# Graph network, pass 2: order of the one-hots, kind of the first dense group, and size of the output parts

### What is the reference?

```python
# layer 0: messages * gates summed per destination, update MLP, two layer norms -> x
deg  = segment_sum(ew, col)                     # edge weights and self loops
dinv = where(deg > 0, rsqrt(deg), 0)
h    = x @ W
out  = segment_sum(h[row] * (dinv[row] * ew * dinv[col])[:, None], col) + b
x    = layernorm(x + out)
```

### What does the change do?

The dense kinds are taken in the order P, B, P, B, P instead of B, P, B, P, P, so the first dense group is a stored one and its first 45 chunks are summed at the end of pass 1. The counts stay: 24 stored, 16 built. The buffers of the two parities change places. Gathered groups are dealt out anew: none in turns 0 and 1, two in a turn with a built group, one in a turn with a stored group, one more in turns 12, 22 and 32, and the last two at the end. On VectorE the one-hots of the next built group stand ahead of the output blocks, not behind them. Output blocks are finished three at a time (17 parts instead of 25). Two waits of VectorE and TensorE for the end of pass 1 move to later places.

```diff
-KINDS = "BPBPP"
+KINDS = "PBPBP"
+FIRST_BUILT = KINDS.index("B")
+NONE_YET = (0, 1)
+ONE_MORE = (12, 22, 32)
...
-    ends = DENSE[1:] + [MIXED]
-    turns = [[g for g in range(d + 1, e)] + [d] for d, e in zip(DENSE, ends)] + [list(range(MIXED, NG))]
+    turns, taken = [], 0
+    for q, d in enumerate(DENSE):
+        n = 0 if q in NONE_YET else (2 if KIND[q] == "B" else 1) + (q in ONE_MORE)
+        turns.append(GATHERED[taken:taken + n] + [d])
+        taken += n
+    turns.append(GATHERED[taken:])
...
-    for b in [0] + list(range(1, NB, 2)):
-        n = 1 if b == 0 else 2
+    for b in [0] + list(range(1, NB, 3)):
+        n = 1 if b == 0 else 3
...
-        unit_b = [a[:, 0:TG * CELLS] for a in (wide, edges_1)]
+        unit_b = [a[:, 0:TG * CELLS] for a in (edges_1, wide)]
...
-        agg_t = sb("agg_t", [ND, 2 * P])
+        agg_t = sb("agg_t", [ND, 3 * P])
...
-        y = sb("y", [P, 2, ND])
+        y = sb("y", [P, 3, ND])
...
# SyncE, end of pass 1
-                load(1)
+                load(0)
...
# TensorE, sums of a dense group
                 if d == 0 and chunks[0] == 0:
-                    pe.wait_ge(s_xs, NB)
-                    pe.wait_ge(s_xstc, NB)
+                    pe.wait_ge(s_xs, NB - LAST)
+                    pe.wait_ge(s_cellc, TG // 2)
...
# TensorE, end of pass 1
                 for k in range(TG // 2):
-                    cells2(0, k)
+                    cells2(FIRST_BUILT, k)
                 block1b(NB - LAST - 1)
+                dense_sums(0, range(0, NB - LAST))
...
# TensorE, pass 2
+                    elif q == 0:
+                        pe.wait_ge(s_xs, NB)
+                        dense_sums(0, range(NB - LAST, NB))
...
# VectorE
-            dve.wait_ge(s_xstc, NB)
...
                     for g in turn:
                         if g not in DENSE:
                             gathered2(GATHERED.index(g), g)
+                    if q + 1 < NTURN and KIND[q + 1] == "B" and q + 1 != FIRST_BUILT:
+                        for m in range(2):
+                            dense2(q + 1, m)
                     for b, n, ready, _ in PARTS:
                         if ready == q - 1:
                             block2(list(range(b, b + n)))
-                    if q + 1 < NTURN and KIND[q + 1] == "B":
-                        for m in range(2):
-                            dense2(q + 1, m)
...
+                            if q == 0:
+                                dve.wait_ge(s_xstc, NB)
                             dve.wait_ge(s_win3, PLACE[turn[-1]] + 1)
```

More of the change, by code:

```diff
@@ L620, in cells2, with dense_sums @@
                 mm.then_inc(s_cells, 1)
+            def dense_sums(d, chunks):
+                if d == 0 and chunks[0] == 0:
+                    pe.wait_ge(s_xs, NB - LAST)
+                    pe.wait_ge(s_cellc, TG // 2)
+                if chunks[0] == 0:
+                    wait(pe, s_rowsumc, d - 1)
+                    if KIND[d] == "B":
+                        wait(pe, s_rowsumc, d)
+                        pe.wait_ge(s_cellc, TG * (BUILT.index(d) + 1))
+                    else:
+                        pe.wait_ge(s_loaded[d % 2], 16 * sum(e % 2 == d % 2 for e in STORED if e <= d))
+                for c in chunks:
+                    if KIND[d] == "B":
+                        mm = nc.tensor.matmul(ps_bt[0:TW, 0:ND], unit_b[d % 2][:, TW * c:TW * (c + 1)], x_nat[:, c, :],
+                                              start=(c == 0), stop=(c == NB - 1))
+                    else:
+                        mm = nc.tensor.matmul(raw_sums(d), x_nat[:, c, :],
+                                              unit_b[d % 2].rearrange("p (k x) -> p k x", k=TG)[:, :, WD * c:WD * (c + 1)],
+                                              start=(c == 0), stop=(c == NB - 1))
+                if chunks[-1] == NB - 1:
+                    mm.then_inc(s_rowsum, 1)
             def close1():
@@ L665, in dense_cells @@
             def dense_cells(d):
-                for k in range(TG // 2 if d == 0 else 0, TG):
+                first = TG // 2 if d == FIRST_BUILT else 0
+                for k in range(first, TG):
                     cells2(d, k)
-                    if k == 0:
+                    if k == first:
                         turn_over(d - 1)
-                    if k == 1:
+                    if k == first + 1:
                         place_sums(d - 1)
@@ L678, in outputs @@
                         block2(b, n)
-            def dense_sums(d, chunks):
-                if d == 0 and chunks[0] == 0:
-                    pe.wait_ge(s_xs, NB)
-                    pe.wait_ge(s_xstc, NB)
[L684 to L700, removed]
             def turn_over(d):
@@ L883, in dense2 @@
                     wait(act, s_rowsum, d - 1)
-                    for k in range(TG // 2 if d == 0 else 0, TG):
+                    first = TG // 2 if d == FIRST_BUILT else 0
+                    for k in range(first, TG):
                         cells2(d, k)
-                        if k == 0:
+                        if k == first:
                             turned(d - 1)
-                        if k == 3:
+                        if k == max(first, 3):
                             outputs(d - 1)
@@ L891, in dense2 @@
                 else:
-                    turned(d - 1)
-                    outputs(d - 1)
+                    if d > 0:
+                        turned(d - 1)
+                        outputs(d - 1)
                     act.wait_ge(s_rowsum, d + 1)
@@ L1206, in end1 @@
                 close1(True)
-                dense2(0, 0)
+                dense2(FIRST_BUILT, 0)
                 last = list(range(NB - LAST, NB))
@@ L1211, in _ @@
             run_pass(dve, step1, lambda b: block1a(b, False), ahead=True, even=LAG + 1, end=end1, close=close1, finish=finish1)
-            dve.wait_ge(s_xstc, NB)
             def step2(k, v, easy, b):
                 g, u = SLOTS * k + v, v % 2
+                if isinstance(g, int) and g == 0:
+                    dve.wait_ge(s_xstc, NB)
                 one_hot(hot[u], dst_rel[:, ds(TG * g, TG)])
@@ L1243, in usual2 @@
             def usual2():
-                dense2(0, 1)
+                dense2(FIRST_BUILT, 1)
                 for q, turn in enumerate(TURNS2):
```

### What does the profiler show before the change?

The page is one execution under the profiler, slowest core; times in us unless marked ns, Lnnn a source line. Parts: engine busy times, 40 slices in busy tenths (PEclk is TensorE's granted clock), DMA queues, the critical chain, the costliest instruction groups (busy, mean ns, idle before and its releaser), DMA issues.

```text
span 1696.1 us, 31802 instructions
## 1 busy us (share of the span) xinstructions
PE 1443.6 (85%) x11180; PEld 1276.3 (75%) x11181; DVE 1163.2 (69%) x3297; ACT 560.7 (33%) x993; POOL 1178.4 (69%) x1257
## 2 busy tenths in 40 slices
PE   3527999999999999999998883898989989898986
PEld 2416878778887787877877772797978879797976
DVE  5314988998898898898888874454545564554544
ACT  1103545454554554554454441111111111211110
POOL 7776777777777777777777724777777777767620
PEclk9768999999999999999999996999999999999987
DMA  3423434444444443444434431344343444443421
GB/s 108 120 64 122 129 115 131 120 125 124 119 132 118 127 131 115 131 128 117 131 113 129 115 137 32 100 162 142 121 159 104 161 150 135 139 153 102 155 75 67
DMA packets 80039, 205.94 MB, mean 121 GB/s; under 512 B 39325, under 2 KB 40893, under 8 KB 76703
## 3 DMA queue, kind: packets, MB, share of 16 engines
q1 hardware_dynamic: 28688, 127.68, 19.9%
q0 software_dynamic: 39808, 61.22, 16.7%
q10 hardware_dynamic: 11376, 14.90, 3.0%
HBM read 139.91 MB, written 63.80 MB: 120 GB/s over the span
## 4 chain that ended last, share of the span: by engine, by line
PE 40%; DVE 32%; DVEq 14%; issue 7%; POOL 2%; DMA 2%; another core or an unknown queue 2%; ACT 1%; ACTq 0%; POOLq 0%
PE ps_bt L693 8%; DVE shared L1123 7%; PE ps_xt L696 5%; PE ps_hid L696 5%; PE ps_win L721 4%; PE ps_xt L618 4%; PE ps_hid L618 4%; DVE logit L1112 3%; DVE edges L1088 3%; DVEq L1111 3%; DVE shared L1119 3%; PE ps_hid L539 3%; POOL rows L423 2%; DVEq L1035 2%
## 5 line engine op out<-in xcount | busy, mean ns | idle before, releaser
L423 POOL DMA_INDIRECT rows<-in_x_nat,idx x782 | 740.6, 947 | 244.0 <-issue 236.8
L423 POOL DMA_INDIRECT rows<-x1s_table,idx x462 | 435.9, 944 | 201.8 <-issue 138.0
L539 PE MATMUL ps_hid<-w,edges 128*128 128x192 f32 x1568 | 326.5, 332 | 0.0
L539 PEld LDWEIGHTS ps_hid<-w,edges 128*128 128x128 f32 x1568 | 273.5, 195 | 14.5 <-issue 1.7
L1123 DVE TENSOR_TENSOR shared<-cell,ps_fix 128x1200 f32<-128x1200 f32 (+1 forms) x128 | 218.3, 1706 | 0.0
L772 ACT ACTIVATE edges<-ps_hid 128x768 f32<-128x768 f32 x196 | 158.9, 811 | 172.6 <-PE ps_hid L539 171.7
L1265 DVE TENSOR_TENSOR acc<-acc,ps_win 96x80 f32 x98 | 23.0, 234 | 242.7 <-PE ps_win L712 227.4
L486 PE MATMUL ps_win<-hot,edges 128*98 128x80 f32 x1568 | 155.9, 254 | 29.0 <-DVE acc L1037 28.8
L486 PEld LDWEIGHTS ps_win<-hot,edges 128*98 128x98 f32 x1568 | 148.1, 170 | 41.2 <-DVE edges L1088 39.0
L513 PE MATMUL ps_xt<-ident,rows 128*96 128x128 f32 x784 | 107.7, 282 | 72.9 <-ACT shared L812 39.4
L513 PEld LDWEIGHTS ps_xt<-ident,rows 128*96 128x96 f32 x784 | 88.1, 130 | 88.5 <-ACT shared L812 49.5
(11 more groups left out here) (157 smaller groups left out, 2296.5 us busy)
## 6 DMA issues: line engine op xcount, KB each, us to landing
b_table<-shared SPq DMA_DIRECT2D x96, 600.0 KB, 3.4
edges<-b_table SPq DMA_DIRECT2D x12, 2400.0 KB
wide<-b_table SPq DMA_DIRECT2D x12, 2400.0 KB
rows<-in_x_nat,idx POOLq DMA_INDIRECT x782
edges<-in_edge_t ACTq DMA_DIRECT2D x96, 128.0 KB
rows<-x1s_table,idx POOLq DMA_INDIRECT x462, 2.5
wide<-in_x_t SPq DMA_DIRECT2D x1, 2376.5 KB
out_nodes<-y SPq DMA_DIRECT2D x49, 48.0 KB
```

What stands on the lines that cost most here:

```text
L423: nc.gpsimd.indirect_dma_start(out=rows[slot][:, k, :], out_offset=None, in_=table, in_offset=bass.IndirectOffsetOnAxis(ap=idx[:, TG * g + ...
L539: mm = nc.tensor.matmul(ps_hid[j][:, HC * q:HC * (q + 1)], feat[u][:, P * m:P * (m + 1)], w1[:, :], start=False, stop=(q == 1))
```

### How fast was the old version?

| | before |
|---|---|
| time, median of 3 runs (lowest to highest) | 1703.13 us (1698.9 to 1704.04) |
| the profiled execution: its time / its span | 1697.87 us / 1696.1 us |
| busy: TensorE / VectorE / GpSimd / ScalarE | 1443.6 / 1163.2 / 1178.4 / 560.7 us |
| last rows of `x1s_table` in memory | 1032.6 us |
| sums of the first dense group end on TensorE | 1065.5 us |
| sums of the last dense group end on TensorE | 1674.9 us |
| busy TensorE in 1020 to 1040 / 1040 to 1060 us | 4.90 / 10.17 us |
| granted TensorE clock in the same stretches | 0.58 / 0.74 |

### Did it help?

The kernel now needs 3.6% less time.

| | before | after |
|---|---|---|
| time, median (lowest to highest) | 1703.59 us (1698.9 to 1704.42) | 1641.41 us (1636.99 to 1642.84) |
| the profiled execution: its span | 1696.1 us | 1639.6 us |
| sums of the first dense group end on TensorE | 1065.5 us | 1036.3 us |
| sums of the second dense group end on TensorE | | 1051.1 us |
| sums of the last dense group end on TensorE | 1674.9 us | 1616.9 us |

The ratio is 0.9636, 95% interval 0.9611 to 0.9661: 3.6% faster, or 62 us on a kernel of 1700 us. (The traced execution of the kernel before was one of its quicker ones, so the spans differ by 56.5 us only.) The time lies inside the forecast range, near its lower end.

What follows compares the result with a forecast made beforehand. TensorE was taken to set the pace in pass 2, with GpSimd's gathers capping the gain. Terms 55 + 20 - 30 = 45 us faster gave 1657 us, range 1636 to 1676 us.

Steps and rivals of the forecast that it cites:

- 55.1 us of waits at the cells: Pass 2, first cells of built groups: TensorE's 31.5 + 23.6 us of waits for VectorE's one-hots, nearly all expected to go.
- Output blocks three at a time: VectorE in pass 2: three blocks take near 6.6 us, between the dense one-hots and the next turn's two gathered one-hots.
- The sum 55 + 20 - 30: Whole kernel: waits removed at the cells plus work moved ahead at the hand-over, less new waits, gives 45 us gained.
- Give-back of 30 us at the gathered sums: Pass 2: TensorE waits about 4 us in six or seven turns, 1 us in a few others, together 30 us.
- 20 us at the hand-over: Between the passes: TensorE works from about 1030 us, groups 0 and 1 done near 1052 us, 20 us moved ahead.
- The cap by GpSimd's gathers: Pass 2: gathers end at 1607 us at the earliest, a tail of some 20 us follows, not under about 1630 us.
- The strongest way to slower: Pass 2: pushed-back accumulations stall TensorE 5 us per built turn, 2 us per stored; about 1755 us; slower 0.04.

### Why the prediction came out as it did

The kernel became 62 us faster (1703.6 to 1641.4 us); 45 were forecast. The two traced executions, from which the terms are taken, differ by 56.5 us (spans of 1696.1 and 1639.6 us): the one of the kernel before was 5.7 us quicker than that kernel's median, and no trace shows where a median execution spends these.

The main cause of the measured gain is that TensorE waits less for VectorE around the costly turns. A costly turn holds a stored dense group (its matrix loaded from memory), and into it falls an output part (two or three output blocks that VectorE finishes together) while VectorE must also make the one-hots of a built group (its matrix made on the spot) for the next turn. From the end of the first built group's sums to the last dense sums TensorE's waits for VectorE's one-hots fell from 48.7 to 15.5 us, the cells (the matmuls that make the matrix of a built group) ran less often at the slow clock (158.5 to 143.9 us), and the gathered sums (the matmuls over rows that GpSimd fetched) more often (7.9 us longer). That stretch is 38 us shorter for the same work. The second cause is the hand-over between the passes, 20 us. The end of the kernel is 1.5 us longer. Differences between kernels below are taken from their ratios to the kernel before, timed beside each; plain times against the changed kernel differ by about 2 us less, as the kernel before took 1703.6 us beside it and 1700.2 to 1700.5 us beside the others.

- **TensorE sets the pace, and its 55.1 us of waits at the cells go with the order of the one-hots.** Right for 48.9 us: with that order alone, on the kernel before, these waits fell to 6.2 us. The long one that stayed, 5.9 us, is in the hand-over, where no output part falls; in the kernel before it took 6.1 us and ended at 1036.4 us, ahead of the 1065.5 us from which the forecast counted its gain of 20 us. So the forecast counted these 6 us twice, in the 55 and in the 20. After what the order gives back, it is worth 25 to 30 us: with the order alone the kernel took 1670.2 us, 30 us faster than before, and with the order alone put back 1664.6 us, 25 us slower than the changed kernel.
- **Output blocks three at a time were counted only as a cost ("near 6.6 us").** This step failed. Three blocks took 5.9 us where two took 5.5, since most of it is a chain of small dependent operations. And with parts of two put back the kernel took 1670.3 us, 31 us slower. The reason is where the parts fall: with two, ten of the costly turns, with three, five. In three of the ten the wait was not for VectorE's one-hots: ScalarE's copies of the cells stood behind a copy for the next output part. With parts of three and the one-hots first, but the dense kinds and the gathered groups dealt to the turns as before, there are 15, and the kernel took 1705.8 us, slower than before. So the size of the parts paid only together with the new kinds and deal.
- **The sum 55 + 20 - 30 priced the waits at the cells at their own length.** This is the largest term that was missing. After a wait of 6.4 us the granted clock was 0.50 (1.2 GHz) for the next 2.4 us. Behind the hand-over the cells took 158.5 us before and 143.9 us after, 14.6 us that no wait shows. The Trainium skill describes the same in "TensorE: Matmul & The Clock Gate", section "HAM oscillation — how this bites in real kernels": waits that come back each round let the array restart at half rate each time. The trace agrees: behind each of the nine long waits the first four matmuls took 2.37 us, where undisturbed ones take 1.2 us.
- **Give-back of 30 us at the gathered sums, in six or seven turns and a few smaller ones.** The mechanism was right, the size nearly: five turns with waits of 14.5 us, three more of 0.3 us, and 7.9 us of slow clock, 23 us. A last wait of 4.4 us lies behind the last dense sums, where the kernel before waited for other things; that end is 1.5 us longer in all.
- **20 us at the hand-over.** Right. The forecast point was 1052 us for the end of the second dense group, and it came at 1051.1 us. Against 1065.5 us that is 14.4 us, with a stored group more (8.5 us) and two gathered groups less (2.7 us) done by then: 20.2 us. Summing nothing before the border took 1648.8 us, so the early sums are 7 to 9 us of it. With the hand-over and the new deal, but the one-hots behind the blocks and parts of two, the kernel took 1702.5 us, no gain: it has ten of the costly turns and not eight, and the cells behind each wait lost 2.6 us and not 1.9.
- **The cap by GpSimd's gathers, not under 1630 us.** The floor of the gathers was right and was reached: they ran through, with 0.6 us of waits for accumulations instead of 18.0, and ended at 1606.5 us, where 1607 was forecast as the earliest. The tail behind them was 33 us and not 20. The last gathered sums began at 1622.7 us and waited for one-hots, not for rows.

With the terms as measured, waits 48.7 + slow cells 14.6 - give-back 23.4 + hand-over 20.2 - end 1.5 = 58.6 us, 2 us over the 56.5 us of the spans. That the forecast of 45 us came as near as it did is in part luck: counting 6 us twice made up for a part of the 15 us of slow clock that were left out and of the 5 us by which the give-back was set too high.

The strongest way to slower, stalls of TensorE behind the pushed-back blocks and accumulations, is real: the kernel with 15 of the costly turns waited 44.8 us for gathered one-hots, which stand behind them, and was 36 us slower than the one with eight. The changed kernel has too few of them for it to win.

### What carries over to other kernels?

When engines walk one static list of turns, list for each turn what the helper engine must do and how long the leading engine gives it, and count the turns that overflow. A change of order sets the price of such a turn; a change of batch size or deal sets their number, so judge them together. Price a wait of TensorE at its length plus the slower matmuls behind it: here 6.1 us of wait at the cells cost 1.9 us more (2.6 us in the kernels with the new deal), and 2.5 us at the gathered sums 1.4 us more. And look at each wait before you add it to a gain elsewhere: one of nine lay in the stretch whose gain was already counted.

### What did the runs show of the hardware?

- Waits as short as 2.5 us were followed by matmuls below full clock (0.62 over the next 4.33 us; 32 gathered matmuls in 4.33 us, not 2.70). The price did not follow the length: in the changed kernel 32 such matmuls took 4.5 us behind a wait of 2.2 us and 3.2 us behind one of 2.8 us.
- ScalarE kept its program order: a copy of the cells stood behind a copy that waited 5.30 us for VectorE, and TensorE waited 4.9 us for it.
- A third block in a chain of small VectorE operations cost 0.4 us on 5.5 us. The root's steps of 0.16 us follow each other every 0.24 us, on two elements a partition as on three.
- GpSimd's gathers kept their pace beside the loads of 2.4 MB: busy 3.25 of 4.33 us (75%) at 408 GB/s, and 6.36 of 8.30 us (77%) at 48 GB/s.
